# First expert layer as plain float32 products in place of three products of rounded parts

### Which function is being tuned?

```python
buf = jnp.zeros((E * capacity + 1, d), x.dtype).at[slot_safe].set(x_rep)
packed = buf[:E * capacity].reshape(E, capacity, d)          # 16 x 640 x 128
h = jax.nn.gelu(jnp.einsum('ecd,edf->ecf', packed, w1) + b1[:, None, :], approximate=False)   # 16 x 640 x 512
expert_out = jnp.einsum('ecf,efd->ecd', h, w2) + b2[:, None, :]                               # 16 x 640 x 128
gathered = expert_out.reshape(E * capacity, d)[jnp.clip(slot, 0, E * capacity - 1)]
out = (gathered * w).reshape(tokens, k, d).sum(axis=1)
```

### What does the change do?

The transposed rows go to one float32 tile `xeT`, and the products read it and `w1` as loaded. The tiles of rounded parts and of remainders, and VectorE's work that filled them, are gone. TensorE now waits for the load of `w1` itself. SyncE issues the load of the slots ahead of that of `w1`, and the load of `w1` waits for the last chunk of the expert that held the buffer.

```diff
-        w1_hi = sb("w1_hi", [P, 2, F], F32R)
-        w1_lo = sb("w1_lo", [P, 2, F], F32R)
-        xeT_hi = sb("xeT_hi", [P, 2, CAP], F32R)
-        xeT_lo = sb("xeT_lo", [P, 2, CAP], F32R)
+        xeT = sb("xeT", [P, 2, CAP])
...
-                        sp.wait_ge(s_w1s, e + 1)
-                        settle(sp, s_mark)
-                        load_w1(e + 2, par)
                         sp.wait_ge(s_xT, e + 1)
                         settle(sp, s_mark)
                         load_slots(e + 2, par)
+                        sp.wait_ge(s_hp, e * 4 + 4)
+                        settle(sp, s_mark)
+                        load_w1(e + 2, par)
                         sp.wait_ge(s_ye, e * 2 + 3)
                         settle(sp, s_mark)
                         load_w2(e + 2, par)
...
-                    v.tensor_copy(xeT_hi[:, par, 0:512], bank_x[:, 0, :])
-                    v.tensor_copy(xeT_hi[:, par, 512:CAP], bank_x[:, 1, 0:CAP - 512]).then_inc(s_xhi, 1)
-                    dve.wait_ge(s_xhi, e + 1)
-                    v.tensor_tensor(out=xeT_lo[:, par, 0:512], in0=bank_x[:, 0, :], in1=xeT_hi[:, par, 0:512], op=ALU.subtract)
-                    v.tensor_tensor(out=xeT_lo[:, par, 512:CAP], in0=bank_x[:, 1, 0:CAP - 512],
-                                    in1=xeT_hi[:, par, 512:CAP], op=ALU.subtract).then_inc(s_xT, 1)
-
-                def split_w1(e, par):
-                    if not isinstance(e, int) or e > 1:
-                        dve.wait_ge(s_hp, e * 4 - 4)
-                    dve.wait_ge(s_w1[par], e * 8 + (16 - 8 * par))
-                    v.tensor_copy(w1_hi[:, par, :], w1[:, par, :]).then_inc(s_w1hi, 1)
-                    dve.wait_ge(s_w1hi, e + 1)
-                    v.tensor_tensor(out=w1_lo[:, par, :], in0=w1[:, par, :], in1=w1_hi[:, par, :],
-                                    op=ALU.subtract).then_inc(s_w1s, 1)
+                    v.tensor_copy(xeT[:, par, 0:512], bank_x[:, 0, :])
+                    v.tensor_copy(xeT[:, par, 512:CAP], bank_x[:, 1, 0:CAP - 512]).then_inc(s_xT, 1)
...
-                        pe.wait_ge(s_w1s, e + 1)
+                        pe.wait_ge(s_w1[par], e * 8 + (16 - 8 * par))
...
-                            for a, b in ((w1_hi, xeT_hi), (w1_hi, xeT_lo), (w1_lo, xeT_hi)):
-                                last = t.matmul(bank_h[:, c % 2, hf, 0:HALF], a[:, par, chunk], b[:, par, cols],
-                                                start=(b is xeT_hi and a is w1_hi), stop=(a is w1_lo))
+                            last = t.matmul(bank_h[:, c % 2, hf, 0:HALF], w1[:, par, chunk], xeT[:, par, cols],
+                                            start=True, stop=True)
```

More of the change, by code:

```diff
@@ L1034, in experts @@
         s_xT = sem("s_xT")
-        s_xhi = sem("s_xhi")
-        s_w1hi = sem("s_w1hi")
-        s_w1s = sem("s_w1s")
         s_hp = sem("s_hp")
@@ L1137, in slots_out @@
                     v.tensor_copy(of_expert(goals, e), xe[:, par, :, C:ROW].rearrange("p j a -> p (j a)")).then_inc(s_goals, 1)
-                    v.tensor_copy(xeT_hi[:, par, 0:512], bank_x[:, 0, :])
-                    v.tensor_copy(xeT_hi[:, par, 512:CAP], bank_x[:, 1, 0:CAP - 512]).then_inc(s_xhi, 1)
-                    dve.wait_ge(s_xhi, e + 1)
-                    v.tensor_tensor(out=xeT_lo[:, par, 0:512], in0=bank_x[:, 0, :], in1=xeT_hi[:, par, 0:512], op=ALU.subtract)
-                    v.tensor_tensor(out=xeT_lo[:, par, 512:CAP], in0=bank_x[:, 1, 0:CAP - 512],
-                                    in1=xeT_hi[:, par, 512:CAP], op=ALU.subtract).then_inc(s_xT, 1)
-                def split_w1(e, par):
-                    if not isinstance(e, int) or e > 1:
-                        dve.wait_ge(s_hp, e * 4 - 4)
-                    dve.wait_ge(s_w1[par], e * 8 + (16 - 8 * par))
-                    v.tensor_copy(w1_hi[:, par, :], w1[:, par, :]).then_inc(s_w1hi, 1)
-                    dve.wait_ge(s_w1hi, e + 1)
-                    v.tensor_tensor(out=w1_lo[:, par, :], in0=w1[:, par, :], in1=w1_hi[:, par, :],
-                                    op=ALU.subtract).then_inc(s_w1s, 1)
+                    v.tensor_copy(xeT[:, par, 0:512], bank_x[:, 0, :])
+                    v.tensor_copy(xeT[:, par, 512:CAP], bank_x[:, 1, 0:CAP - 512]).then_inc(s_xT, 1)
                 dve.wait_ge(s_routed, B)
                 v.tensor_tensor(out=gap[:, :], in0=routed[:, 1, :], in1=routed[:, 0, :], op=ALU.subtract).then_inc(s_gap, 1)
-                split_w1(0, 0)
                 slots_out(0, 0)
-                split_w1(1, 1)
                 slots_out(1, 1)
@@ L1192, in _ @@
                 for e in (2, 3):
-                    split_w1(e, e % 2)
                     slots_out(e, e % 2)
@@ L1197, in _ @@
                     for e, par in ((k * 2 + 2, 0), (k * 2 + 3, 1)):
-                        split_w1(e, par)
                         slots_out(e, par)
```

### Where does the old version spend its time?

How to read it: one execution, slowest core, us unless ns; L and a number is a source line. 1 busy time by engine, 2 the same in 40 slices (tenths; PEclk the granted TensorE clock), 3 DMA queues, 4 the chain that set the end, 5 groups by cost and what they waited for, 6 DMA issues and landing times. The chain is left out here.

```text
span 1077.1 us, 19914 instructions
## 1 busy us (share of the span) xinstructions
PE 968.3 (90%) x6464; PEld 683.0 (63%) x6464; DVE 765.2 (71%) x2235; ACT 693.3 (64%) x1738; POOL 711.6 (66%) x614
## 2 busy tenths in 40 slices
PE   3869999999999999999999999999998719999970
PEld 2546676667666766666676667666765518889870
DVE  4658878887887888879878887887788324344425
ACT  4558868786888688767858786888687204333323
POOL 4747767787778778877877777778678031445560
PEclk8789999999999999999999999999999858999995
DMA  4940000000001000000100000101000012333428
GB/s 150 325 147 21 31 21 21 24 26 29 26 26 36 19 32 26 26 28 24 38 29 26 24 25 28 26 26 37 21 30 31 24 32 65 110 101 118 126 67 239
DMA packets 68377, 60.85 MB, mean 56 GB/s; under 512 B 11143, under 2 KB 54446, under 8 KB 68032
## 3 DMA queue, kind: packets, MB, share of 16 engines
q1 hardware_dynamic: 63680, 52.12, 16.0%
q0 software_dynamic: 4608, 7.62, 2.1%
HBM read 40.26 MB, written 21.31 MB: 57 GB/s over the span
## 5 line engine op out<-in xcount | busy, mean ns | idle before, releaser
L620 DVE CUSTOM_DVE_ANT_0 bank_s<-bank_s,hidden 128x128 f32<-128x128 f32 (+3 forms) x512 | 239.3, 509 | 93.9 <-PE bank_s L856 93.3
L734 ACT ACTIVATE prob<-bank_s,negm 128x128 f32<-128x128 f32 (+3 forms) x512 | 263.7, 524 | 11.1 <-DVE negm L620 11.1
L451 POOL TENSOR_TENSOR swp<-sc,sinw 128x512 f32<-128x512 f32 x128 | 162.3, 1290 | 106.5 <-DVE sc L686 106.5
L856 PE MATMUL bank_s<-qkT 64*128 64x128 f32 (+3 forms) x1024 | 208.9, 485 | 0.0
L430 POOL TENSOR_TENSOR rot<-rot,swp 128x512 f32<-128x512 f32 x128 | 171.8, 1362 | 45.5 <-DVE rot L648 44.1
L897 PE MATMUL bank_t<-ident,prob 128*128 128x128 f32 x1280 | 190.4, 280 | 7.0 <-DVE probT L599 6.4
L444 POOL TENSOR_TENSOR rstd<-ssv,half 128x16 f32<-128x16 f32 x64 | 186.9, 2920 | 5.0
L757 ACT ACTIVATE raw<-bank_m 128x384 f32<-128x384 f32 x248 | 121.6, 490 | 97.8 <-PE bank_m L878 97.7
L897 PEld LDWEIGHTS bank_t<-ident,prob 128*128 128x128 f32 x1280 | 143.7, 142 | 38.2 <-DVE probT L599 20.4
L918 PE MATMUL bank_o<-probT,raw 128*64 128x512 f32 (+3 forms) x1024 | 155.4, 446 | 9.0 <-DVE outT L609 7.2
L918 PEld LDWEIGHTS bank_o<-probT,raw 128*64 128x64 f32 x1024 | 69.3, 139 | 109.1 <-issue 91.4
(11 more groups left out here) (126 smaller groups left out, 1611.5 us busy)
## 6 DMA issues: line engine op xcount, KB each, us to landing
invT<-inverse SPq DMA_DIRECT2D x128, 128.0 KB, 2.8
w<-in_w SPq DMA_DIRECT2D x32, 256.0 KB, 2.9
packed<-empty SPq DMA_DIRECT2D x10, 516.0 KB, 5.8
xe<-packed SPq DMA_DIRECT2D x16, 322.5 KB, 4.2
results<-empty SPq DMA_DIRECT2D x8, 512.0 KB, 6.7
inverse<-rinvT SPq DMA_DIRECT2D x256, 1.0 KB
rows<-results SPq DMA_DIRECT2D x16, 256.0 KB, 5.2
x<-in_x SPq DMA_DIRECT2D x8, 256.0 KB, 2.8
```

What stands on the lines that cost most here:

```text
L451: last = g.tensor_tensor(out=dst[:, :, :, lo:lo + D // 2], in0=src[:, :, :, hi:hi + D // 2], in1=tab[:, :, None, lo:lo + D // 2].to_broadc ...
L620: v.tensor_tensor_reduce(out=bank_s[:, q % 2, h, 0:(q + 1) * P], in0=bank_s[:, q % 2, h, 0:(q + 1) * P], in1=hidden[:, T - (q + 1) * P:T], ...
L734: return a.activation(prob_tile(h, q), bank_s[:, q % 2, h, 0:(q + 1) * P], ACT.Exp, scale=-1.0, bias=negm[:, q, h:h + 1], accum_out=psums[ ...
L856: last = t.matmul(bank_s[:, q % 2, h, 0:keys], qkT[D * h:D * h + D, par, 0, q * P:keys], qkT[D * h:D * h + D, par, 1, 0:keys], start=True, ...
```

### How fast was the old version?

| what | before |
|---|---|
| median of three runs | 1079.31 us |
| profiled execution, its time | 1078.8 us |
| profiled execution, its span | 1077.1 us |
| TensorE matmul busy | 968.3 us (90%), 6464 instructions |
| VectorE busy | 765.2 us (71%) |
| ScalarE busy | 693.3 us (64%) |
| GpSimd busy | 711.6 us (66%) |

### What was predicted before the run?

TensorE becomes the only limit: +1.5 us in the loop, +1.5 against 1 us saved at the start, the last bias 0.8 us sooner, together about +1 us, so 1080.2 us, range 1077.0 to 1083.8.

### Did it help?

The kernel needs nearly the same time, 0.33% less.

The changed kernel takes 1076.15 us (median of nine runs, 1074.14 to 1077.70) against 1079.31 us (nine runs, 1078.35 to 1080.40). The ratio is 0.9967, with a 95% interval of 0.9957 to 0.9977: 0.33% faster. The prediction was 1080.2 us with a range down to 1077.0 us, and its likeliest case was no change.

A forecast was written before the change was run, and what follows sets the result against it.

The forecast's parts named there:

- likeliest case: Whole kernel: a time within 0.2% of before, given a chance of 0.54.
- two waits: Experts' loop: TensorE waits 0.38 us for VectorE's remainders and, every second expert, for the rows' load; both go.
- What the products add: Experts' loop, TensorE: plain float32 products cost 0.27 to 0.37 us more per two chunks, 0.55 to 0.75 an expert.
- strongest way to slower: Experts' loop: a plain 320-column product takes 0.29 us, an expert 9.9 us, the kernel 1084 us; slower by over 0.2%: 0.30.
- The step that failed: Experts' loop: 8.97 us of products plus 0.55 to 0.75 make 9.5 to 9.7 us per expert against 9.46.
- a loss of 1.5 us: Experts' loop: some 13 turns on the path lose about 0.1 us each, +1.5 us.
- the half microsecond that the prediction saw: Experts' loop: time per expert left beside TensorE's products, 9.46 us against 17.93 us of products for two experts.
- the longer products at the lower clock: Start of the experts: longer products estimated at +1.5 us, against 1 us of remainders saved.
- the bias ahead of GpSimd's last scatters: End of the kernel: it comes some 0.8 us sooner, and the last expert's longer products hide behind the scatters.

### Why was the prediction wrong?

**What bounds the kernel, and what goes.** The prediction said that TensorE sets the pace of the experts' loop but for two waits, one for the remainders on VectorE and one for the load of the rows, and that the change removes both. That both go was right: in the changed kernel TensorE's records fill all 111.86 us of twelve turns, and after sixteen output instructions the next group starts as soon at a first product (970.59 to 972.38 us, 1.79 us), where the wait for the remainders had stood, as at a third chunk (974.53 to 976.32 us, 1.79 us). Taking the remainders away was needed: with plain products but the remainders still made, a turn took 9.98 us and the kernel 1086.57 us (ratio 1.0072). The order of the loads counts for less: with only the loads of w1 and of the rows put back in the old order, a turn took 9.45 us in the trace and the kernel 1076.75 us (ratio 0.9980), not clearly apart from the changed kernel's 0.9967. The changed kernel has 9.32 us a turn.

**What the products add.** Predicted was 0.55 to 0.75 us an expert. A run with three float32r products on rounded parts alone, in which VectorE still rounds w1 and which is otherwise nearly the changed kernel, took 8.70 us a turn, 0.62 us less than 9.32. But it waits 0.16 us a turn for that rounding (its first product starts 1.86 us after sixteen output instructions, its third chunk 1.70 us after), so TensorE's own work there is about 8.54 us, and the plain products add about 0.78 us: slightly more than predicted. An instruction of 320 columns takes 0.27 us (eight in 974.53 - 972.38 = 2.15 us), as scaled from 128 columns, and not the 0.29 us with which the prediction worked out its strongest way to slower. The Trainium skill ("FP8 and Floating Point Precision", TensorE Precision Notes) has true float32 as four passes, and ("TensorE: Matmul & The Clock Gate", Back-to-back issue gap) a warm gap of N / 2.4 + 2.5 ns for a single isolated matmul; with two passes of 320 columns to an instruction that is an estimate of 0.269 us, and the trace agrees with its 0.27 us. By the same gap a float32r product of 320 columns, taken as one pass, would take an estimated 0.136 us; the trace of before has 0.146, and the measurement decides.

**The step that failed: what TensorE needed before.** The prediction took the busy time of the products, 17.93 us for two experts, as work that cannot be closed up: 8.97 us an expert, and with the addition 9.5 to 9.7 us, slower than the 9.46 us of before. The run with rounded parts alone did the same number of products in 8.70 us an expert, in one turn in 8.59 us, and without its wait for the rounding about 8.54 us would do. The busy time overstated the need by some 0.43 us because the record of a product runs on while the next one is fed. Sixteen output instructions have a record of 1.95 us, but where nothing waits the next group starts 1.70 us after they do (968.03 to 969.73 us in the kernel before). So before a wait the last quarter of a microsecond of a record hides idle time. In the kernel before, the sixteen ahead of the first product at 966.17 us started 2.32 us before it:

```profile
963.85 1.95 PE L1274 MATMUL bank_y<-w,hT 128*128 128x128 f32 x16
```

So 2.32 - 1.70 = 0.62 us were lost there, of which the trace shows 0.38 us as a wait for the remainders. The wait for the load of the rows hides in the same way; it is the rest, some 0.4 us an expert on average. 8.54 + 0.78 = 9.32 us is the measured turn; 8.97 us with the predicted addition made 9.5 to 9.7. The Trainium skill ("Perfetto Trace Analysis", Identifying the Most-Contended Engine) warns that the busy share of matmuls is no good measure of how close a kernel is to its limit, because pipelined instructions look smaller in the trace. The warning holds here, but the other way round: the record is the longer of the two, 1.95 us against 1.70 us, and the measurement decides.

A smaller part of the miss is the base of comparison. The prediction measured the turn of before on two experts, 9.46 us; over twelve turns it was 9.55 us. Together the loop gave 12 x (9.55 - 9.32) = 2.7 us where a loss of 1.5 us was forecast. The main cause of the gain is that TensorE had stood for some 1.0 us an expert (9.55 - 8.54), twice the half microsecond that the prediction saw (9.46 - 8.97), and that the change freed all of it for 0.78 us of longer products.

**The start.** Predicted were +1.5 us for the longer products at the lower clock and -1 us for the remainders. From the first transposes to the first product, 3.31 us became 2.38 us, as predicted. The longer products cost only 0.5 us (16.35 to 16.82 us from the first product to that of expert 2). So this stretch became 0.5 us shorter (19.66 to 19.20 us), where 0.5 us longer was forecast. In these two executions the granted clock rose from 0.50 to full 4.2 us after the first product in the changed kernel, and 6.1 us after it in the kernel before. Why it rose sooner isn't shown: in the run with rounded parts alone, with the same kind of products as before, it rose about 4 us after.

**The end.** Predicted was that the bias ahead of GpSimd's last scatters comes 0.8 us sooner. From the last transposes in the loop to that addition, 2.58 us became 1.72 us. From there to the landing of the last scatter 21.4 us passed in both kernels, in chains of waits that hold no TensorE row, so the last expert's longer products did hide behind them.

### What carries over to other kernels?

TensorE's floor in a loop is not its busy time: add up the distances from start to start of its groups where nothing waits, and take the idle time to be larger than the brackets show. Trading work on an idle engine for longer work on the busy one pays when that work stood in the busy engine's turn, and then by the whole stretch that TensorE stood, less what the products add: here about 1.0 us freed and 0.78 us spent. A wait that is left in place takes the gain back: with the remainders still made the turn went from 9.55 to 9.98 us, and in the traces the order of two loads alone was worth 0.13 us of the 0.23 us a turn. A run that is meant to show the floor can hold a hidden wait too: look for the same pair of groups at another place of the turn, and compare the distances.

### What was not expected of the hardware?

The loads of 322.5 KB took a median of 4.4 us from issue to landing, and one of them 4.84 us, with a transfer of 256 KB issued 0.7 us ahead, against a median of 3.9 us when issued first: the order of the issue cost more than the 0.7 us by which it was late.

The clock at the start of the experts rose at different distances from the first product in kernels with like products: 6.1 us in the kernel before, and about 4 us in the run with rounded parts alone. The changed kernel's own time scatters by 3.6 us over nine runs, against 2.1 us before; that the clock is the reason isn't shown. Here are the windows of the kernel after around the rise:

```profile
894.00:894.50 0.50, 0.50 (x2) 0.30 (x1) 0.50 (x2) 0.49 (x2) 0.00 (x0) 0.50 0.00 0
894.50:895.00 0.50, 0.50 (x3) 0.23 (x2) 0.50 (x4) 0.50 (x1) 0.00 (x0) 0.96 0.00 0
```

The third number from the end is the granted clock: half of full speed (1.2 GHz) up to 894.5 us, and full (2.4 GHz) from just after, with TensorE busy through both windows. In the kernel before the same step came between 897.5 and 898.0 us (0.54 in that window, 1.00 in the next).
